# Two experts' low parts subtracted on GpSimd, with the transfers and the set-up work in another order

### Which function is being tuned?

```python
# x: (8, 256, 512), one adapter index for each of the 8 batches
H     = einsum('btd,od->bto', x, W)                    # 2048 tokens x 512
xa    = einsum('btd,brd->btr', x, A[adapter_idx])      # rank 16
h     = H + einsum('btr,bor->bto', xa, Bm[adapter_idx]) * scalings[adapter_idx]
logits = h @ w_gate                                    # 8 experts
top_logits, top_idx = top_k(logits, 2); weights = softmax(top_logits)
# the tokens are sorted by expert, and each expert e does
out_e = (silu(h @ wi_0[e]) * (h @ wi_1[e])) @ wo[e]    # 512 -> 256 -> 512
return x + sum over the two experts of weights * out_e
```

### What was edited?

The low parts of the six pairs of experts 0 and 1 are subtracted by GpSimd, after its adapter gathers and ahead of its token gathers, each when ScalarE has made the high part. VectorE keeps expert 2's three early pairs and all late ones, and has no weights to split between its tables and the list. On TensorE the turns of the adapters' second factors (`turn_b`) come one place earlier, the second half of batch 2 is cut in two around the last of them, and the counting products come ahead of the adapter part of batch 2 and of batch 3's first half. SyncE loads `x` of batch 1 ahead of three adapter operands, fills `y_rows` and starts `out` earlier, and loads expert 4 after the last store of `h` has landed. ScalarE's and VectorE's lists follow the new order.

```diff
             sp.dma_start(w_nat[:], w).then_inc(w_nat_in, 16)
+            load_x(1)
             sp.dma_start(b_nat[:], b_all).then_inc(b_nat_in, 16)
             sp.dma_start(a_raw[:], a_all).then_inc(a_in, 16)
             sp.dma_start(b_raw[:], b_rows).then_inc(b_in, 16)
-            load_x(1)
...
             load_expert(0)
+            fill(GROUP, 10)
+            fill(10, BLOCKS)
             store_y(0)
             store_y(1)
-            fill(GROUP, 10)
+            load_expert(1)
+            start_out(0)
+            start_out(1)
...
             store_y(13)
-            load_expert(4)
             group_stored(2)
             store_y(14)
             store_y(15)
             group_stored(3)
+            load_expert(4)
             sp.wait_ge(y_done, BLOCKS)
...
             copy_y(2)
             copy_y(3)
             scale_xa(6)
-            copy_b(4)
+            copy_b(5)
             scale_xa(7)
-            copy_b(5)
+            copy_b(6)
+            copy_b(7)
             split_pair(0)
             copy_y(4)
             copy_y(5)
-            copy_b(6)
-            copy_b(7)
...
             V.tensor_copy(expert_i[:], expert_f[:]).then_inc(tables_done, 1)
-            for u in range(PAIRS):
-                split_pair(u)
-
             dve.wait_ge(list_done, 1)
...
-            for u in range(PAIRS, EARLY_PAIRS):
+            for u in range(POOL_PAIRS, EARLY_PAIRS):
                 split_pair(u)
...
+            def split_pair(u):
+
+                e, i = pair(u)
+                if u > 0:
+                    pool.wait_ge(w_lo_pool, u)
+                else:
+                    pool.wait_ge(a_ready, BATCHES)
+                pool.wait_ge(w_hi_done, u + 1)
+                nc.gpsimd.tensor_tensor(lo(e, 2 * i, 2), loaded(e, 2 * i, 2), hi(e, 2 * i, 2).bitcast(F32), ALU.subtract).then_inc(w_lo_pool, 1)
+
+            for u in range(POOL_PAIRS):
+                split_pair(u)
             pool.wait_ge(tables_done, 2)
...
-            base(2, 1)
-            turn_b(6)
-            delta(2)
+            base(2, 1, (0, 1))
             turn_b(7)
-            base(3, 0)
+            base(2, 1, (2, 3))
             pe.wait_ge(setup_done, 1)
             pe.wait_ge(b_copied, BATCHES)
             pe.wait_ge(chosen_done, 1)
             all_chosen = chosen[:].rearrange("p t e -> p (t e)")
             mm(ps_rank, upper[:], all_chosen, start=True, stop=True)
             mm(ps_count, ones[:], all_chosen, start=True, stop=True).then_inc(rank_done, 1)
+            delta(2)
+            base(3, 0)
```

More of the change, by code:

```diff
@@ L36 @@
 EARLY_PAIRS = 3 * PAIRS
+POOL_PAIRS = 2 * PAIRS
 LATE_PAIRS = {-1: (9,), 0: (10, 11), 1: (12, 13), 2: (14, 15), 3: (16, 17), 4: (18, 19), 5: (20,), 6: (21,), 7: (22,), 8: (23,)}
@@ L282, in build @@
     ones_done, w_hi_done, w_lo_done = S("ones_done"), S("w_hi_done"), S("w_lo_done")
+    w_lo_pool = S("w_lo_pool")
     t_yt, t_yt_hi, t_yt_lo = S("t_yt"), S("t_yt_hi"), S("t_yt_lo")
@@ L384, in _ @@
             load_expert(0)
+            fill(GROUP, 10)
+            fill(10, BLOCKS)
             store_y(0)
             store_y(1)
-            fill(GROUP, 10)
+            load_expert(1)
+            start_out(0)
+            start_out(1)
             store_y(2)
             store_y(3)
-            fill(10, BLOCKS)
-            load_expert(1)
+            start_out(2)
+            start_out(3)
+            start_out(4)
             sp.wait_ge(y_filled, 32)
@@ L394, in _ @@
             store_y(5)
-            start_out(0)
             sp.wait_ge(b_turned, BATCHES)
@@ L400, in _ @@
             store_y(7)
-            start_out(1)
-            start_out(2)
-            start_out(3)
+            start_out(5)
+            start_out(6)
             store_y(8)
             store_y(9)
-            start_out(4)
-            start_out(5)
+            start_out(7)
             group_stored(1)
@@ L410, in _ @@
             store_y(11)
-            start_out(6)
-            start_out(7)
             sp.wait_ge(list_done, 1)
@@ L472, in _ @@
             split_wt(3)
+            split_x(1)
             act.wait_ge(a_in, 16)
@@ L476, in _ @@
             nc.scalar.copy(b_hl[:, 0], b_raw[:]).then_inc(b_hi_done, 1)
-            split_x(1)
             act.wait_ge(g8_done, 1)
@@ L504, in _ @@
             scale_xa(5)
+            copy_b(4)
             copy_y(2)
@@ L626, in _ @@
             split_wt(3)
-            dve.wait_ge(a_hi_done, 1)
-            low(a_cat[:, :, :, 1, :], a_raw[:], a_cat[:, :, :, 0, :]).then_inc(a_lo_done, 1)
             dve.wait_ge(const_in, 16)
@@ L635, in _ @@
             chain(V.tensor_copy(gate[:], const(C_GATE, EXPERTS, ROWS).unsqueeze(1).to_broadcast([ROWS, BATCHES, EXPERTS])))
[L636 to L644, removed]
             shape = [AROWS, BATCHES, ADAPTERS]
@@ L652, in _ @@
             V.tensor_copy(tile2[:], const(C_TILE2, 2 * TILES))
+            shape = [P, BATCHES, 2 * RANK]
+            V.tensor_scalar(select_r[:, :, 2 * THIRD:4 * THIRD], mask[:].unsqueeze(2).to_broadcast([P, BATCHES, 2 * THIRD]), 0.0, None, ALU.mult)
+            for g in (0, 1, 4):
+                final = V.tensor_tensor(select_r[:, :, g * THIRD:(g + 1) * THIRD], mask[:].unsqueeze(2).to_broadcast(shape),
+                                        const(C_SAME, 2 * RANK).unsqueeze(1).to_broadcast(shape), ALU.mult)
+            final.then_inc(b_select, 1)
+            split_x(1)
+            dve.wait_ge(a_hi_done, 1)
+            low(a_cat[:, :, :, 1, :], a_raw[:], a_cat[:, :, :, 0, :]).then_inc(a_lo_done, 1)
+            dve.wait_ge(b_hi_done, 1)
+            low(b_hl[:, 1], b_raw[:], b_hl[:, 0]).then_inc(b_lo_done, 1)
             split_x(2)
@@ L965, in _ @@
             first_product(5)
+            turn_b(4)
             delta(1)
-            turn_b(4)
             logits(4)
             first_product(6)
+            turn_b(5)
             base(2, 0)
@@ L972, in _ @@
             first_product(7)
-            turn_b(5)
+            turn_b(6)
             logits(6)
             logits(7)
-            base(2, 1)
-            turn_b(6)
-            delta(2)
+            base(2, 1, (0, 1))
             turn_b(7)
-            base(3, 0)
+            base(2, 1, (2, 3))
             pe.wait_ge(setup_done, 1)
@@ L999, in split @@
             def split(e):
-                pe.wait_ge(w_lo_done, PAIRS * (e + 1))
+                if PAIRS * (e + 1) <= POOL_PAIRS:
+                    pe.wait_ge(w_lo_pool, PAIRS * (e + 1))
+                else:
+                    pe.wait_ge(w_lo_done, PAIRS * (e + 1) - POOL_PAIRS)
             pe.wait_ge(tables_done, 1)
```

### What does the profiler show before the change?

The page is one execution under the profiler, slowest core; times in us unless marked ns, Lnnn a source line. Parts: engine busy times, 40 slices in busy tenths (PEclk is TensorE's granted clock), DMA queues, the critical chain, the costliest instruction groups (busy, mean ns, idle before and its releaser), DMA issues.

```text
span 285.2 us, 4976 instructions
## 1 busy us (share of the span) xinstructions
PE 265.5 (93%) x1342; PEld 214.7 (75%) x1342; DVE 132.4 (46%) x297; ACT 128.7 (45%) x244; POOL 113.7 (40%) x93
## 2 busy tenths in 40 slices
PE   8989997997987987999999999999999999999980
PEld 3549896777866866888888888888888888888870
DVE  3295853699938776455232323232323232323210
ACT  5366855570527756545343434343434343434330
POOL 0033120000350675463556364556464646452333
PEclk9999999999999999999999999999999999999998
DMA  7995878985699799656485657475566565565255
GB/s 235 407 410 223 288 269 325 399 279 223 221 321 410 241 347 353 139 81 127 90 136 95 128 95 127 90 127 98 97 126 126 96 123 99 93 128 74 37 76 74
DMA packets 17574, 52.98 MB, mean 186 GB/s; under 512 B 2384, under 2 KB 2400, under 8 KB 17200
## 3 DMA queue, kind: packets, MB, share of 16 engines
q0 software_dynamic: 8848, 21.06, 39.7%
q1 hardware_dynamic: 8704, 31.62, 29.9%
HBM read 38.26 MB, written 22.28 MB: 212 GB/s over the span
## 4 chain that ended last, share of the span: by engine, by line
PE 69%; DVE 12%; DMA 10%; ACT 2%; issue 2%; SPq 2%; POOLq 1%; POOL 0%; ACTq 0%
PE bank L1012 17%; PE bank L1067 11%; PE bank L1069 11%; PE bank L1068 11%; PE bank L1051 5%; PE bank L880 4%; DMA out<-scaled,idx_s 3%; DVE weights L588 3%; DMA x_raw<-in_xT 3%; DMA yg<-y_rows,idx_g 3%; PE bank L1058 3%; PE bank L867 2%; PE bank L868 1%; DVE q_val L743 1%; PE bank L915 1%
## 5 line engine op out<-in xcount | busy, mean ns | idle before, releaser
L846 POOL DMA_INDIRECT out<-scaled,idx_s x39 | 62.6, 1606 | 76.8 <-ACT scaled L541 36.6
L833 POOL DMA_INDIRECT yg<-y_rows,idx_g x39 | 43.2, 1108 | 60.7 <-issue 48.9
L1067 PE MATMUL bank<-weights,yt_hi 128*128 x156 | 64.6, 414 | 0.0
L1069 PE MATMUL bank<-weights,yt_hi 128*128 x156 | 61.1, 391 | 0.0
L1068 PE MATMUL bank<-weights,yt_lo 128*128 x156 | 60.8, 389 | 0.0
L1012 PE MATMUL bank<-weights,it_hi 128*128 x160 | 55.1, 387 | 1.0 <-ACT scaled L541 0.8
L588 DVE TENSOR_TENSOR yt_lo<-bank,yt_hi 128x512 fp32r<-128x512 f32 x39 | 27.0, 691 | 56.7 <-ACT yt_hi L560 56.7
L560 ACT CAST yt_hi<-bank 128x512 fp32r<-128x512 f32 x39 | 22.9, 587 | 50.4 <-PE bank L1051 50.3
L555 ACT ACTIVATE inter<-bank 128x256 f32<-128x256 f32 x39 | 15.1, 386 | 51.5 <-PE bank L1069 51.5
L784 DVE TENSOR_TENSOR inter<-inter,bank 128x256 f32<-128x256 f32 x39 | 16.4, 420 | 47.0 <-ACT inter L555 47.0
L1012 PEld LDWEIGHTS bank<-weights,it_hi 128*128 128x128 f32 x160 | 29.8, 188 | 7.6 <-issue 1.7
(11 more groups left out here) (152 smaller groups left out, 300.9 us busy)
## 6 DMA issues: line engine op xcount, KB each, us to landing
raw<-in_experts SPq DMA_DIRECT2D x24, 512.0 KB, 10.6
y_rows<-y_sb SPq DMA_DIRECT2D x16, 256.0 KB, 5.4
out<-in_x SPq DMA_DIRECT2D x8, 512.0 KB, 5.6
x_raw<-in_xT SPq DMA_DIRECT2D x7, 512.0 KB, 10.9
y_rows<-in_x SPq DMA_DIRECT2D x2, 1536.0 KB, 8.9
wt_raw<-in_wT SPq DMA_DIRECT2D x4, 256.0 KB, 4.0
w_nat<-in_w SPq DMA_DIRECT2D x1, 1024.0 KB, 7.9
yg<-y_rows,idx_g POOLq DMA_INDIRECT x39, 4.3
```

Source lines behind the costliest of these rows:

```text
L833: pool.indirect_dma_start(yg[:, s], None, y_rows, bass.IndirectOffsetOnAxis(idx_g[:, t:t + 1], 0)).then_inc(yg_in[s], 16)
L846: pool.indirect_dma_start(out, bass.IndirectOffsetOnAxis(idx_s[:, t:t + 1], 0), scaled[:, s], None, compute_op=ALU.add).then_inc(added[s], 16)
L1067: mm(ps_h[par][:], yt_hi[:, par, k], hi(e_up, k), start=(k == 0), stop=False)
L1069: final = mm(ps_h[par][:], yt_hi[:, par, k], lo(e_up, k), start=False, stop=(k == KD - 1))
```

### What were the times without the change?

| what | value |
|---|---|
| profiled execution | 287.04 us, its span 285.2 us |
| TensorE (PE) busy | 265.5 us, 93% of the span |
| VectorE (DVE) busy | 132.4 us, 46% |
| ScalarE (ACT) busy | 128.7 us, 45% |
| GpSimd (POOL) busy | 113.7 us, 40% |
| a pair's low part on VectorE, 128x1024 | 24 times, mean 1219 ns |
| a load of one pair, 512 KB | median 10.6 us from issue to landing |
| a store of one block of `h`, 256 KB | median 5.4 us |

### What did the forecast say?

The prediction took TensorE, busy for 93% of the span, as the bound. Its terms, -1.5 - 1.0 - 1.7 - 1.0 + 2.0 = -3.2 us, led from 286.7 to 283.5 us, range 279.5 to 288.0 us.

### Did it help?

Run time went up by 2.0%.

The changed kernel takes 292.24 us against 286.60 us for the kernel before on the same chip: a ratio of 1.0196 (95% interval 1.0171 to 1.0221), slower by 2.0% and outside the range that was forecast. Its profiled execution took 293.04 us with a span of 291.2 us, against 285.2 us.

A forecast was written before the change was run, and what follows sets the result against it.

The forecast's parts named there:

- The gain of the new order: TensorE's waits around the hand-over from first stage to tiles: -1.5, -1.0, -1.7 and -1.0 us.
- TensorE's wait for the turned adapter factor: TensorE's wait for a copy of that factor: half a block of products behind the turn ends it, 1.51 us.
- the gather waits: TensorE's waits of 0.66 and 1.05 us for the first gathers: gathers start about 7 us sooner, saving 1.7 us.
- the first tiles to stall less: Fifth gather comes earlier, with expert 4's load behind the last store of the token rows: 1 us saved.
- The load of expert 4: Expert 4 is loaded about when its first high parts are due on ScalarE: 2 us added.
- GpSimd's own duration: A two-operand subtraction of 1024 columns on GpSimd: about 2.5 us, 15 us for six, during VectorE's tables.
- sharing slows it: VectorE slows beside GpSimd, so only 1 us of TensorE's 2.01 us wait for the one-hots counts as won.
- a gain of 1.0 us at TensorE's wait for the one-hots: Counts some 4 us earlier start the one-hots earlier; 1 us of TensorE's 2.01 us wait is won.
- What the offload was to relieve: Three VectorE subtractions, 3.47 us, leave the way between tables and list, helping gathers start about 7 us sooner.
- the way to the slower side: GpSimd's subtractions end after 75 us, one-hots and gathers come some 3 us later, expert 4 stalls ScalarE: about 289 us.

### Why was the prediction wrong?

The main cause, outright: while GpSimd ran its six subtractions of 2.40 us, VectorE's chain of short instructions, from the counts of the experts' choices to the one-hots out of which TensorE makes the token list, got through about one instruction per subtraction and took 26.15 us instead of 13.93. TensorE stood 11.10 us for the one-hots instead of 2.01. With the new order of transfers and products kept and the subtractions put back on VectorE, the kernel took 279.13 us, 0.9712 of the kernel before; the changed kernel, with both, took 292.24 us, 1.0196 of it.

- *The gain of the new order: right, and sized too low.* I expected TensorE's wait for the turned adapter factor to go, the gather waits to go and the first tiles to stall less. All three happened. Alone, the order is worth 2.9%, about 8 us, where my terms added up to about 5. In its trace the list product (the product of the one-hots) starts at 60.19 us instead of 65.61, without a wait, and the 39 tiles take 2.0 us less from the first to the last. The waits that are gone are 1.51 us for the turned factor, all 2.01 us for the one-hots (I had counted 1.0), 2.57 us for three gathers, and 1.20 us early in the first stage for the low part of batch 1's `x`, for which I had no term. Together they are 7.3 us; the span got 7.5 us shorter.
- *The load of expert 4: wrong, and small.* I charged 2 us for loading it later. ScalarE waited 0.3 us for an expert's pieces after the change, and not at all with the order alone.
- *GpSimd's own duration: right.* I estimated 2.5 us for a subtraction of 1024 columns from a cast of 384; it measured 2.40. The Trainium skill, "GPSIMD Engine Reference", section 3.1, gives 4497 ns for a two-input addition of 2048 float32 columns; half of that, as an estimate for 1024 columns, is 2.25 us. This trace is a little above that.
- *The step that failed: what a collision costs.* I read a subtraction on VectorE of 1.53 us instead of 1.22, beside a cast of GpSimd of 0.51, as "sharing slows it", and took 1 us off the gain. The runs showed another thing: VectorE's instruction waits until GpSimd's ends. The row that I had read already fits this: the cast had 0.45 us left when VectorE's subtraction started, and that lost 0.31 us, little only because the cast was short. Beside a subtraction of 2.40 us the scan, with 2.27 us left, lost 2.13 us (2.55 instead of 0.42), and a cast of 32 columns, with 1.74 us left, lost 1.60 us (1.78 instead of 0.18): each time the rest of GpSimd's instruction less 0.14 us. Each such VectorE instruction pays it again. Five groups of instructions lost 12.25 us, which is the whole delay of the one-hots against an undisturbed chain. Where my sum had a gain of 1.0 us at TensorE's wait for the one-hots, that wait grew by 9.1 us.
- *The shape of the collision is shown.* With three subtractions on GpSimd instead of six, VectorE lost 6.3 us, on the scan and the two instructions behind it as in the changed kernel, and the kernel took 286.15 us. With all six cut into pieces of 128 columns, GpSimd was busy for 27.0 us instead of 14.4, yet VectorE lost 5.9 us instead of 12.2 and the kernel took 285.73. A loss that follows the rest of one GpSimd instruction, whatever the size of VectorE's own, is a wait for that instruction's end, not a share of a bandwidth. The Trainium skill, "SBUF — State Buffer", section "Who interferes with whom", says it so: the pair of ports that the two engines share is an exclusive lock, held for a whole instruction; VectorE's instructions with two inputs in SBUF contend for it with a GpSimd instruction that reads SBUF, some copies, casts and scalar operations can, and on Trainium2 a reduction never does. This trace agrees: the reduction to `slot_f` took 0.42 us in the middle of a subtraction, as it did without one.
- *The new order and the offload made each other worse.* The offload alone, in the old order, made the kernel 1.035 of what it was, the order alone 0.9712; multiplied that is 1.005, but together they measured 1.0196. VectorE's losses fit this: in the old order the first subtraction is over before the counts come, and VectorE loses 8.9 us between counts and one-hots; in the new one the counts come 0.2 us before the first subtraction starts, and it loses 12.2.
- *What the offload was to relieve was no longer on the path.* I counted the three subtractions that stood on VectorE between its tables and the token list, 3.47 us, as a delay of the gathers. With the order alone they stand there still, and TensorE waits for no gather.
- *A cost that I had left out: the clock.* TensorE stood idle from 60.98 us; its granted clock was 0.50 from 64 to 76 us, and the list product took 5.26 us instead of 3.04.

Of the way to the slower side that I had named, only the part on VectorE came. I had GpSimd's subtractions end after 75 us and expert 4 stall ScalarE; the subtractions ended at 62.65 us and ScalarE waited 0.3 us. The one-hots, which I put some 3 us later than before, were 6.5 us later.

### What carries over to other kernels?

An idle GpSimd is no free VectorE: before work is moved there, look at what VectorE does in that very stretch, and count up to one whole GpSimd instruction for each VectorE instruction of the kinds that were held here: those that read two operands from SBUF, casts, and a scalar operation on 32 columns (2.34 us instead of 0.17, with the subtractions on GpSimd in the old order). A chain of short dependent instructions is a bad neighbour: here 1.86 us of work took 14.11 us. A stretch in which VectorE waits would be a better place (not tried here). Where the overlap can't be avoided, short GpSimd instructions give the path back sooner: cut in eight, the same subtractions cost VectorE half as much.

### What did the runs show of the hardware?

The price of a collision did not depend on the size of the VectorE instruction but on what GpSimd's had left. In four collisions, of a subtraction of 1024 columns beside a cast (before the change), of the scan and of a cast of 32 columns (after it), and of a subtraction of 16 columns (with the subtractions on GpSimd in the old order), GpSimd's instruction had 0.45, 2.27, 1.74 and 2.15 us left, and VectorE's lost 0.31, 2.13, 1.60 and 2.01 us. It goes both ways: with each of GpSimd's subtractions cut into eight pieces of 128 columns, a piece took 0.46 us at the median and 2.50 us beside VectorE's widest one-hots.

TensorE's granted clock in the wait, in the trace of the changed kernel (the stretch, then the busy time of TensorE, its weight loads, VectorE, ScalarE and GpSimd with counts, the granted clock, the DMA share and GB/s):

```profile
61.00:62.00 1.00, 0.00 (x0) 0.00 (x0) 1.00 (x1) 0.00 (x0) 1.00 (x1) 1.00 1.48 518
62.00:64.00 2.00, 0.00 (x0) 0.00 (x0) 1.90 (x9) 0.00 (x0) 0.65 (x1) 0.85 0.58 182
64.00:66.00 2.00, 0.00 (x0) 0.00 (x0) 1.76 (x9) 0.00 (x0) 0.00 (x0) 0.50 0.00 0
...
74.00:76.00 2.00, 2.00 (x15) 1.79 (x14) 1.65 (x7) 0.00 (x0) 0.00 (x0) 0.50 0.00 0
76.00:78.00 2.00, 2.00 (x14) 1.77 (x12) 0.59 (x3) 0.00 (x0) 0.00 (x0) 0.74 0.00 0
78.00:80.00 2.00, 2.00 (x11) 1.62 (x10) 1.89 (x6) 0.00 (x0) 0.00 (x0) 1.00 0.00 0
```

The engine had been idle since 60.98 us when the clock fell from 2.4 GHz (1.00) to 1.2 GHz (0.50), and it stayed there while the list product was already running. So a wait costs more than its length: 1.68 us were added between the start of the list product and the first tile, although the wait of 0.66 us for the first gather, which lay in that stretch, had gone. The list product alone took 2.22 us longer.
